# Four places for the maxima in a mixture unit, and GpSimd's split behind the weighting

**Profiler page.** How to read it: one execution, slowest core, us unless ns; L and a number is a source line. 1 busy time by engine, 2 the same in 40 slices (tenths; PEclk the granted TensorE clock), 3 DMA queues, 4 the chain that set the end, 5 groups by cost and what they waited for, 6 DMA issues and landing times.

```text
span 251.6 us, 4021 instructions
## 1 busy us (share of the span) xinstructions
PE 234.9 (93%) x1355; PEld 157.3 (62%) x1355; DVE 174.4 (69%) x514; ACT 118.0 (47%) x240; POOL 122.9 (49%) x173
## 2 busy tenths in 40 slices
PE   7769999989899999999889999999999999999993
PEld 2349876778787878788755555545555453576542
DVE  2995664477777696887679998899988996117023
ACT  2137953311202123100267757567575677785840
POOL 8268981866786985844432510456104461263100
PEclk9979999999999999999999999999999999999999
DMA  6913049959760499510000002960000000000202
GB/s 192 413 35 160 0 69 225 282 117 146 125 172 4 83 149 140 131 47 0 3 1 0 3 5 26 142 91 1 7 3 0 0 0 9 0 0 14 73 3 85
DMA packets 6990, 18.59 MB, mean 74 GB/s; under 512 B 1708, under 2 KB 2220, under 8 KB 6068
## 3 DMA queue, kind: packets, MB, share of 16 engines
q1 hardware_dynamic: 6376, 17.60, 31.4%
q10 hardware_dynamic: 592, 0.71, 0.8%
HBM read 10.77 MB, written 1.08 MB: 47 GB/s over the span
## 4 chain that ended last, share of the span: by engine, by line
PE 48%; DVE 22%; POOL 11%; issue 7%; ACT 6%; DMA 5%; SPq 0%; DVEq 0%; ACTq 0%; POOLq 0%
PE banks L1136 12%; PE banks L1119 10%; PE banks L1047 8%; PE banks L1069 7%; DVE banks L844 5%; DVE mx L839 4%; POOL act_t L482 4%; PE banks L1081 4%; ACT prob L642 3%; PE banks L1155 3%; PE banks L1029 3%; DMA xs<-in_x 2%; DMA cwb<-cw_scratch 2%; POOL gate_up_lo L465 2%; ACT act_t L620 1%
## 5 line engine op out<-in xcount | busy, mean ns | idle before, releaser
L642 ACT ACTIVATE prob<-banks 128x512 f32<-128x512 f32 (+2 forms) x160 | 76.8, 559 | 31.1 <-PE banks L1119 30.8
L1047 PE MATMUL banks<-k_stack,q_stack 128*128 128x512 f32 (+3 forms) x192 | 62.5, 358 | 3.2 <-DVE mx L844 1.6
L844 DVE CUSTOM_DVE_ANT_0 banks<-banks,mask_w 128x128 f32<-128x128 f32 (+3 forms) x128 | 59.4, 511 | 2.0 <-PE banks L1047 1.5
L504 POOL TENSOR_SCALAR_AFFINE_SELECT prob<-prob 128x256 f32<-128x256 f32 x64 | 25.4, 408 | 71.4 <-ACT prob L642 70.8
L1119 PE MATMUL banks<-q_stack,k_stack 128*128 128x512 f32 (+2 forms) x160 | 58.4, 404 | 0.0
L1119 PEld LDWEIGHTS banks<-q_stack,k_stack 128*128 128x128 f32 x160 | 28.6, 188 | 31.2 <-ACT prob L642 22.5
L839 DVE TENSOR_REDUCE mx<-banks 128x1 f32<-128x512 f32 x64 | 41.4, 683 | 5.0 <-PE banks L1047 4.9
L1047 PEld LDWEIGHTS banks<-k_stack,q_stack 128*128 128x128 f32 x192 | 34.7, 188 | 14.0 <-DVE mx L844 6.7
L1136 PE MATMUL banks<-prob,v_aug 128*32 128x512 f32 (+3 forms) x384 | 40.9, 497 | 1.5 <-ACT prob L642 1.1
L620 ACT ACTIVATE act_t<-banks 128x512 f32<-128x512 f32 x16 | 9.6, 599 | 48.5 <-PE banks L1069 48.5
L487 POOL TENSOR_TENSOR act_lo<-act_t,act_hi 128x512 fp32r<-128x512 f32 x15 | 19.3, 1289 | 21.6 <-DVE act_hi L827 21.6
(11 more groups left out here) (156 smaller groups left out, 335.2 us busy)
## 6 DMA issues: line engine op xcount, KB each, us to landing
cwb<-cw_scratch SPq DMA_DIRECT2D x16, 256.0 KB, 4.8
eraw<-in_w_exp SPq DMA_DIRECT2D x4, 768.0 KB, 7.3
q_stack<-qT_hi SPq DMA_DIRECT2D x16, 128.0 KB, 4.9
k_stack<-kT_hi SPq DMA_DIRECT2D x16, 128.0 KB, 5.0
xs<-in_x SPq DMA_DIRECT2D x1, 1024.0 KB, 4.8
q_stack<-qT_lo SPq DMA_DIRECT2D x8, 128.0 KB, 4.9
k_stack<-kT_lo SPq DMA_DIRECT2D x8, 128.0 KB, 6.5
xs<-in_x SPq DMA_DIRECT2D x3, 256.0 KB, 5.1
```

Source lines behind the costliest of these rows:

```text
L504: pool.affine_select(out=part, in_=part, compare_op=ALU.is_ge, fill=0.0, base=0, pattern=[[0, 2], [1, P]], channel_multiplier=-1).then_inc ...
L642: nc.scalar.activation(prob[n % 3][:, heads[0]:heads[-1] + 1, 0:w], STB[s % 4][:, 0:len(heads) * w].rearrange("p (h q) -> p h q", h=len(he ...
L844: ins = nc.vector.tensor_tensor_reduce(src, src, mask_w[:, HALF - w:HALF], 1.0, MASKED, ALU.add, ALU.max, mx[g % 2][:, piece, slot(hh), qt ...
L1047: ins = nc.tensor.matmul(max_bank(g, i)[:, j * wc:(j + 1) * wc], qst[g % 3][:, slot(hh), qt * P:(qt + 1) * P], kst[g % 3][:, hh // 2, k0:k ...
```

**Starting point.**

| | before |
|---|---|
| median of 3 runs | 252.87 us (252.57 to 253.41) |
| the profiled execution | 253.34 us, span 251.6 us |
| PE busy (TensorE matmul) | 234.9 us, 93% |
| DVE busy (VectorE) | 174.4 us, 69% |
| ACT busy (ScalarE) | 118.0 us, 47% |
| POOL busy (GpSimd) | 122.9 us, 49% |

**Reference program.**

```python
xn = _layernorm(x)
# attention: causal softmax over Qf, Kf of 16 heads, made from one fused product
scores = jnp.einsum('bhqd,bhkd->bhqk', Q, K) / jnp.sqrt(D)
probs = jax.nn.softmax(jnp.where(causal, scores, -jnp.inf))
att = einsum('btc,oc->bto', probs @ V, W_proj)
# mixture: all experts for all rows, cw is zero but for the two best
g = jnp.einsum('td,edf->tef', flat, gate_w)
u = jnp.einsum('td,edf->tef', flat, up_w)
a = jax.nn.silu(g) * u
expert_out = jnp.einsum('tef,efd->ted', a, down_w)
y = jnp.einsum('ted,te->td', expert_out, cw) * SCALE
x = x + att + y
```

**Change tried.** The maxima of a unit, and the scores they are taken of, are cut into four parts. TensorE does the first between the two halves of the gate products, the second behind the up product as before, the third in the middle of the down product, the fourth behind it. VectorE takes the first part's maxima ahead of its gate product; behind the up product the other three follow. In the one unit that turns the finished maxima (unit 13) the first part stays behind the gate. With four maxima in a unit the parts were 1, 1, 2 and are 1, 1, 1, 1; with three they were 1, 1, 1 and are 0, 1, 1, 1. GpSimd makes the low parts of the next expert's weights behind the weighting of units 2, 4, 6, 8, 10 and 12 instead of ahead of it.

```diff
--- before.py
+++ after.py
@@ -133,9 +133,9 @@
     return STACK_DMAS + (2 if g >= 3 else 0)
 
 
-def thirds(items):
+def quarters(items):
     items, n = list(items), len(items)
-    return [items[n * k // 3:n * (k + 1) // 3] for k in range(3)]
+    return [items[n * k // 4:n * (k + 1) // 4] for k in range(4)]
 
 
 MAX_COST = [64 + len(u[5]) * u[3] for u in MAXU]
@@ -475,12 +475,12 @@
                 part = slice(2 * c, 2 * c + 2)
                 pool.tensor_tensor(pj_raw[:, part, :], pj_raw[:, part, :], projT[0][:, part, :], ALU.subtract).then_inc(pj_rest, 1)
             for f, (e, hf) in enumerate(MIXU):
-                if hf == 0 and 1 <= e < E - 1:
-                    split_expert(e + 1)
                 pool.wait_ge(cwb_in[f % 3], 16 * (f // 3 + 1))
                 pool.wait_ge(up_used, f + 1)
                 pool.tensor_tensor(act_t[f % 3][:, :], act_t[f % 3][:, :], cwb[f % 3][:, :],
                                    ALU.mult).then_inc(act_w, 1)
+                if hf == 0 and 1 <= e < E - 1:
+                    split_expert(e + 1)
                 if f == len(MIXU) - 1:
                     break
                 pool.wait_ge(act_hi, f + 1)
@@ -866,12 +866,16 @@
 
 
             for f in range(len(MIXU)):
-                parts = thirds(slot_maxima(-1, f))
+                parts = quarters(slot_maxima(-1, f))
+                turning = f > 0 and turns(-1, f - 1)
+                if not turning:
+                    for gi in parts[0]:
+                        row_max(*gi)
                 mix_gate(f)
-                if f and turns(-1, f - 1):
+                if turning:
                     split_max(0)
-                for gi in parts[0]:
-                    row_max(*gi)
+                    for gi in parts[0]:
+                        row_max(*gi)
                 if f >= 1:
                     mix_high(f - 1)
                 mix_up(f)
@@ -880,6 +884,8 @@
                 if f == len(MIXU) - 1:
                     mix_high(f)
                 for gi in parts[2]:
+                    row_max(*gi)
+                for gi in parts[3]:
                     row_max(*gi)
                 if turns(-1, f):
                     join_max(0)
@@ -1056,7 +1062,7 @@
                                     identf[:, :]).then_inc(max_mm, 1)
 
 
-            def gate_or_up(f, b, at, used, ready):
+            def gate_or_up(f, b, at, used, ready, between=()):
                 e, hf = MIXU[f]
                 if f >= 1:
                     pe.wait_ge(used, f)
@@ -1065,17 +1071,23 @@
                     pe.wait_ge(prep_lo, lows(last))
                     pe.wait_ge(prep_hi, last + 1)
                 for c in range(CC):
+                    if c == 1:
+                        for gi in between:
+                            row_scores(*gi)
                     for n, (a, z) in enumerate(SPLIT3):
                         ins = nc.tensor.matmul(b[:, :], egu[e % 2][a][:, at + c * P:at + (c + 1) * P],
                                                xnT[z][:, c, hf * HALF:(hf + 1) * HALF],
                                                start=(c == 0 and n == 0), stop=(c == CC - 1 and n == 2))
                 ins.then_inc(ready, 1)
 
-            def down(f):
+            def down(f, between=()):
 
                 e, hf = MIXU[f]
                 pe.wait_ge(act_lo, f + 1)
                 for t in range(4):
+                    if t == 2:
+                        for gi in between:
+                            row_scores(*gi)
                     tt = hf * 4 + t
                     for n, (a, z) in enumerate(SPLIT3):
                         ins = nc.tensor.matmul(MIXB[tt // 2][:, (tt % 2) * C:(tt % 2 + 1) * C],
@@ -1085,24 +1097,25 @@
                 ins.then_inc(down_mm, 1)
 
             for f, (e, hf) in enumerate(MIXU):
-                parts = thirds(slot_maxima(-1, f))
+                parts = quarters(slot_maxima(-1, f))
+                turning = f > 0 and turns(-1, f - 1)
                 pe.wait_ge(ew_lo, e + 1)
-                gate_or_up(f, GATEB, 0, gate_used, gate_mm)
-                if f and turns(-1, f - 1):
+                gate_or_up(f, GATEB, 0, gate_used, gate_mm, () if turning else parts[0])
+                if turning:
                     turn_max(0)
+                    for gi in parts[0]:
+                        row_scores(*gi)
                 if f == 1:
                     pe.wait_ge(prep_lo, lows(len(PREP) - 1))
                     pe.wait_ge(prep_hi, len(PREP))
-                for gi in parts[0]:
-                    row_scores(*gi)
                 gate_or_up(f, UPB, C, up_used, up_mm)
                 for gi in parts[1]:
                     row_scores(*gi)
                 if f >= 2:
-                    down(f - 2)
+                    down(f - 2, parts[2])
                 if f == len(MIXU) - 1:
                     down(f - 1)
-                for gi in parts[2]:
+                for gi in parts[3]:
                     row_scores(*gi)
             down(len(MIXU) - 1)
```

**Outcome.** Run time went down by 1.1%.

| | before | after |
|---|---|---|
| median, timed together | 252.9 us (252.57 to 253.41) | 250.46 us (249.28 to 251.2) |
| ratio, 95% interval | | 0.9894 (0.9859 to 0.9929) |
| profiled execution, its span | 253.34 us, 251.6 us | 249.83 us, 248.1 us |

The change makes the kernel 2.4 us faster. The profiled execution after is one of the quicker ones, so the two traces differ by 3.5 us of span: 117.36 - 114.55 = 2.8 us up to the tanh of the last unit, the rest behind it.

A forecast was written before the change was run, and what follows sets the result against it. TensorE was taken to set the mixture's pace, held up by other engines; the bound was 3.2 + 2 = 5.2 us, about half counted: 252.9 - 2.5 = 250.4 us, range 248.4 to 252.5 us.

The forecast's parts named there:

- TensorE sets the pace and is held up by others: Mixture, units 6 to 14: 44.4 us against 41.2 us of TensorE's own work, so 3.2 us held up, 0.4 a unit.
- A maximum ahead of the gate fills a hole: VectorE waits 16.0 us for ScalarE ahead of the gate product; a maximum placed there runs in that wait.
- the pair of scores comes apart at the unit's end: Two scores at the unit's end get separated; scores waited 4.6 us for a maximum to free their bank.
- The split ahead of the weighting costs VectorE 5.0 us of waits: GpSimd's split holds the weighting back by 1.25 us and its smaller half, six times; VectorE sees 5.0 us of it.
- The two parts add up: Maximum ahead of the gate and split behind the weighting both give back TensorE's lost time, together at most 5.2 us.
- Both parts only give back: In the mixture, both parts return only what TensorE lost, so the gain is bounded by 3.2 + 2 = 5.2 us.
- half of the bound: Of the 5.2 us bound in the mixture, about half, 2.5 us, was counted as gain.
- a tanh that comes 0.23 us later: A score amid the gate products delays each unit's tanh by 0.23 us; a reason to count only about half the bound.
- a VectorE that stays nearly full: VectorE stays nearly full after the change; a reason to count only about half of the 5.2 us.
- The split behind the weighting falls into GpSimd's own wait: Behind the weighting the split runs in GpSimd's own wait and ends before the next expert's gate products start.
- The other side: Slower case: late split, delayed tanh and waiting maximum cost 0.4 us in each of 13 units, 254.5 us; chance slower 0.09.
- The delayed gate: In the slower case, the delayed tanh and a maximum waiting for its score push VectorE's gate product back.

The follow-up runs named there:

- the split's move alone: Against the kernel before: GpSimd's split put behind the weighting, maxima and scores in three places as before; 251.7 us against 253.09, ratio 0.9951.
- the four places alone: Against the kernel before: maxima and scores cut into four parts, GpSimd's split still ahead of the weighting; 252.3 us against 253.09, ratio 0.9969.

**Why the prediction was right, and which of its steps missed.**

The forecast was 250.4 us, by 2.5 us given back in the mixture; measured were 250.46, 2.4 us less than before. The main cause is the maximum that VectorE now takes ahead of its gate product, in time in which it waited for ScalarE's tanh. With that one maximum and its score put back behind the gate, and all the rest of the change kept, the kernel took 253.1 us, as before (ratio 1.0002, 0.9985 to 1.0019), and the wait for the tanh was 16.8 us; it was 16.0 before and is 10.2 with the change. Units 5 to 8 took 22.66 us in that kernel and 20.42 with the whole change. The maximum was put back together with its score; neither was tried alone.

**TensorE sets the pace and is held up by others: right, and unevenly spread.** The forecast found 3.2 us of lost time in eight units, 0.4 us in each. From the tanh of unit 5 to that of unit 13 the kernel before took 44.06 us and the change 41.99: 2.1 us given back. All of it and more came in the first four units, which went from 23.02 to 20.42 us, 0.65 us a unit, to just what TensorE's own work needs (5.15 us for a unit with four full scores); the other four lost 0.5 us. That the whole 3.2 us were there to be had is shown by a kernel with one of the change's losses mended (the memset below): it took 40.78 us for the eight.

**A maximum ahead of the gate fills a hole: right; that the pair of scores comes apart at the unit's end is worth something: wrong.** With the first maximum behind the gate and the scores spread all the same, units with four maxima took the same 5.4 and 5.6 us as with the split's move alone.

**The split ahead of the weighting costs VectorE 5.0 us of waits: mis-sized.** They are six waits in the trace before. The four ahead of the casts of units 2, 4, 6 and 8 are 0.65 + 0.41 + 0.48 + 1.07 = 2.6 us, the others belong to units 1 and 15, which have no split ahead of them, and in units 10 and 12 there was no wait at all. Moved alone, the split's new place was worth 1.4 us (251.7 against 253.09 us). There the waits ahead of the casts of units 4, 6 and 8, 1.96 us, were gone, but these casts took 1.15 us longer, and the four steps from unit 5 to 9 gained 0.4 us only.

**The two parts add up: only in the total.** Alone the four places gave 0.8 us and the split's move 1.4, together 2.4. But unit by unit they need each other. The step from unit 5 to 6 took 6.06 us; the four places alone left 6.05, the split's move alone 5.87, both 5.18. With a maximum ahead of the gate VectorE is free earlier, and it is the late weighting that it then stands at (the waits for it in units 4, 6 and 8 grew from 1.96 to 3.23 us); with the weighting early but no maximum ahead of the gate, VectorE sits in the tanh's wait as before, and its casts run into the split. With both, the casts of units 4 and 6 took 0.48 and 0.42 us. The 0.8 us of the four places alone is net of two losses: the step from unit 9 to 10 took 6.77 us for 4.87, and the one from unit 2 to 3 6.39 for 4.85, where the first score, now amid the gate products, came ahead of the load it reads. The second is no property of that kernel: the same step varied from 4.87 to 6.24 us between kernels that do the same work up to there, with when that load landed.

**Both parts only give back: wrong, and half of the bound was luck.** The bound was 5.2 us and half of it was counted, for a tanh that comes 0.23 us later and a VectorE that stays nearly full. No row stood behind the half, so that the total came within 0.1 us is luck. VectorE was not nearly full either: of the 80 us from 45 to 125 it was busy for 58.0 before and for 63.6 after. What took from the gain was something that the forecast had put at nothing: the split in its new place can run into VectorE's cast. The casts of units 8 and 10 took 1.30 and 0.92 us instead of 0.42, and the steps behind them went from 4.87 to 5.88 us and from 4.88 to 5.54. These are the two units with three maxima, in which the cut into four leaves the first place empty, 0, 1, 1, 1, so that all three maxima follow the late up product. Either of two edits brings the steps back. With 1, 1, 1, 0 the casts are still long (1.09 and 0.85 us), but the steps took 4.86 and 4.89 us, and the kernel 249.03 us (ratio 0.9845, 0.9815 to 0.9875). With 0, 1, 1, 1 kept and GpSimd's memset of 1.81 us, which moves the split onto the cast, put behind it together with the loads that wait for it, both casts took 0.42 us, the steps 5.07 and 5.12, and the kernel 249.18 us (ratio 0.9846, 0.9814 to 0.9878). Both intervals overlap that of the change (0.9859 to 0.9929), so that these kernels are faster than the change is read from the steps and not shown by the times.

**The split behind the weighting falls into GpSimd's own wait: right for GpSimd, and not for VectorE.** VectorE's cast comes while the split runs and then takes 0.92 or 1.30 us instead of 0.42. Over the casts of units 2, 4, 8 and 10 of the trace after that is 0.50 + 0.06 + 0.88 + 0.50 = 1.9 us of VectorE. At units 8 and 10 it reached the pace: against the kernel with the memset moved the up products come 0.89 and 0.50 us later after the tanh and the steps are 0.81 and 0.42 us longer. How much of the 1.9 us reached the end was not measured by itself.

**The other side, a split that ends after the next gate products could start, did not come.** In the trace after, unit 8's split ends at 84.55 us, and TensorE took the next score before unit 10's gate products only at 85.20, held up by a maximum. The delayed gate did show where its score had to wait for its own load. The sum of that side does not come out as written: 252.9 + 13 x 0.4 - 2.5 is 255.6 us and not 254.5.

**What to carry to other kernels.**

Work of an engine that doesn't hang on the chain belongs into the wait that this engine has in every round, ahead of the operation that waits, and the engine that feeds it must then deliver it earlier too; here that was one score amid the gate products. Look at each round after such a cut: a rule that rounds down left two rounds without their piece in the very place that paid. Look at busy times as well as waits: when work of one engine is moved so that another need not wait for it, the wait can come back as longer instructions, 1.96 us of waits as 1.15 us of casts here. And moving one long filler, a memset, means following who waits for it: an engine that asks for its loads in order and waited for the memset asked for an unrelated one 4.9 us later, and one unit took 9.66 us instead of the 5.12 that it took with the order mended.

**What the hardware showed.**

VectorE's cast from float32 to float32r in SBUF (128x512) takes 0.42 us, but 0.92 and 1.30 us where it starts while GpSimd subtracts two SBUF tensors. In the trace after, the cast of unit 8 starts at 82.65 us, GpSimd's 1.29 us subtraction at 82.38, which ends at 83.67, and the cast ends at 83.95, about as if it began when GpSimd was done. The casts of units 2 and 10 ended 0.28 and 0.29 us after a subtraction of GpSimd too. GpSimd's next subtraction, which starts at 83.63 us while the long cast still runs, took 0.92 us instead of 0.74. The multiplications of VectorE that read a PSUM bank beside the same tile took 0.67 to 0.69 us all through. Where the memset was moved and the cast fell between the GpSimd operations, it took 0.42 us.

The Trainium skill, "SBUF — State Buffer", section "SBUF: two separate sides", says that VectorE in a two-port mode, or with two SBUF inputs, and GpSimd lock a pair of ports against each other for a whole instruction, the later one waiting. The trace agrees: the cast was not slowed in proportion but ended some 0.3 us after GpSimd's subtraction. That the cast runs in such a mode is not shown in any other way.
